# A MoE, attention, MoE layer on one core: three result buffers, spread weight chunks, an emptied dispatch buffer, and shared steps moved

### What is the reference?

```python
B, S, D = 4, 512, 256          # x; 2048 tokens, 16 heads of 128, 16 experts, 2 per token
x = x + 0.5 * ffn(layernorm(x))
x = x + attn(layernorm(x))     # weights are codes * scales of blocks of 32 rows
x = x + 0.5 * ffn(layernorm(x))
def ffn(h):
    logits = h @ router_w.T
    w, idx = top_k(softmax(logits), 2); w = w / sum(w)
    shared = silu(h @ shared_gate_w) * (h @ shared_up_w) @ shared_down_w   # 256 wide
    routed = sum of w * (silu(h @ gate_w[e]) * (h @ up_w[e])) @ down_w[e]  # 128 wide, over both experts e
    return shared + routed
```

### Which lines change?

Results get three buffers instead of two, with six semaphores instead of four. Nine chunks of weights instead of 11 are split ahead of the first FFN's tiles, the other nine with pairs 0 to 6. The second dispatch buffer is emptied region by region during attention, and FFN 2 has no fills. There, three shared steps stand ahead of the tiles and one behind. GpSimd and ScalarE make second copies of half of FFN 2's rows; the scatter for the second expert reads these and no longer waits for the first expert's. Tables, the reading of the tile words, some additions and some waits move. What is shown is the core of the diff.

```diff
-PRE_CHUNKS = 11
-
-EARLY = (2, 2)
+PRE_CHUNKS = 9
+WITH_PAIR = (2, 2, 1, 1, 1, 1, 1)
+
+CHUNK_AT = {2: 9, 3: 10, 4: 11, 6: 12, 8: 13, 10: 14, 12: 15, 14: 16, 15: 17}
+
+RESULTS = 3
+
+EARLY = (2, 3)
 FIRST_PRE = 3
 SECOND_PRE = 9
-
-FILLS_FIRST = (NE, 12)
...
-        m.sg = Pw[:, 4 * D:4 * D + 2 * S].rearrange("p (j n) -> p j n", j=2)
-        m.dnb = Pw[:, 0:2 * 2 * D].rearrange("p (b n) -> p b n", b=2)
-        m.sgr = Pw[:, 4 * D:4 * D + 4 * P].rearrange("p (b j n) -> p b j n", b=2, j=2)
-        m.hr = Pw[:, 4 * D + 4 * P:4 * D + 8 * P].rearrange("p (b j n) -> p b j n", b=2, j=2)
+        m.sg_first = Pw[:, 4 * D:4 * D + 2 * S].rearrange("p (j n) -> p j n", j=2)
+        c = Carver(Pw)
+        m.dnb = c.cut(RESULTS * 2 * D).rearrange("p (b n) -> p b n", b=RESULTS)
+        m.hr = c.cut(4 * P).rearrange("p (b j n) -> p b j n", b=2, j=2)
...
+        m.rows_2 = Rw[:, 0:2 * QB * ROW].rearrange("p (t d) -> p t d", t=2 * QB)
...
+def shared_place(m, f, k):
+    if k < 2 * EARLY[f]:
+        return m.sg_first[:, k % 2].rearrange("p (i d) -> p i d", i=2)
+    return m.sg_later[:, k % 2]
...
-    def fills(f):
-
-        sp.wait_ge(s[f"frow{f}"], 1)
+    sp.dma_start(m.xs_dram[0][SPARE:XROWS, :], t["empty"]).then_inc(s["pads"], 16)
+
+    def fills():
+
+        sp.wait_ge(s["frow0"], 1)
         for e0 in range(0, NE, 8):
             _, at = nc.values_load_multi_w_load_instructions(
                 m.frow[0:1, e0:e0 + 8], engines=[SP_ENGINE], min_val=0, max_val=XROWS - P)
-            for e, v in enumerate(at, e0):
-                yield
-                sp.dma_start(m.xs_dram[f][bass.ds(v, P), :], t["empty"])\
-                    .then_inc(s[f"fill{f}" if e < FILLS_FIRST[f] else "fill_on"], 16)
-
-    def tile_loads(f, more_fills):
+            for v in at:
+                sp.dma_start(m.xs_dram[0][bass.ds(v, P), :], t["empty"]).then_inc(s["fill0"], 16)
+
+    def empty_region(e):
+
+        rows = m.xs_dram[1][e * REGION:min((e + 1) * REGION, XROWS), :].rearrange("(a p) d -> a p d", p=P)
+        sp.dma_start(rows, t["empty"].unsqueeze(0).broadcast_to([rows.shape[0], P, ROW])).then_inc(s["empty"], 16)
+
+    def tile_loads(f):
         sp.wait_ge(s[f"toff{f}"], 1)
-        sp.wait_ge(s["pads"], 32)
-        sp.wait_ge(s[f"fill{f}"], 16 * FILLS_FIRST[f])
+        if f == 0:
+            sp.wait_ge(s["pads"], 16)
+            sp.wait_ge(s["fill0"], 16 * NE)
         for half in ("scat_a", "scat_b"):
             sp.wait_ge(s[half], 16 * 2 * QB * (f + 1))
         sp.wait_ge(s["scat_2"], 16 * NT * (f + 1))
@@ -340,16 +361,12 @@
             _, at = nc.values_load_multi_w_load_instructions(
                 m.toff[0:1, i0:i0 + 8], engines=[SP_ENGINE], min_val=0, max_val=XROWS - P)
             for i, v in enumerate(at, i0):
-                if f == 0 and i >= 2 and i % 2 == 0 and PRE_CHUNKS + i // 2 - 1 < NCHUNK:
-                    chunk(PRE_CHUNKS + i // 2 - 1)
-                if i == FILLS_FIRST[f] < NE:
-
-                    sp.wait_ge(s["fill_on"], 16 * (NE - i))
+                if f == 0 and i in CHUNK_AT:
+                    chunk(CHUNK_AT[i])
                 if i >= NT:
                     sp.wait_ge(s["r_xt"], NPAIR * f + i // 2 - NT // 2 + 1)
-                    sp.wait_ge(m.res[i % 4], RES_F * f + 16 * ((i - NT) // 4 + 1))
+                    sp.wait_ge(m.res[i % (2 * RESULTS)], RES_F * f + 16 * ((i - NT) // (2 * RESULTS) + 1))
                 sp.dma_start(m.rows[:, i % NT, :], m.xs_dram[f][bass.ds(v, P), :]).then_inc(m.xs_in[i % NT], 16)
-                next(more_fills, None)
...
-    f0 = fills(0)
-    for _ in range(FILLS_FIRST[0] + 1):
-        next(f0, None)
-    for c in range(9, PRE_CHUNKS):
-        chunk(c)
-    tile_loads(0, f0)
+    fills()
+    tile_loads(0)
...
+            e = (n - PARTS_G - HG) // 2
+            if n % 2 and e <= NE:
+                empty_region(e)
...
-    f1 = fills(1)
-    for _ in range(FILLS_FIRST[1] + 1):
-        next(f1, None)
-    tile_loads(1, f1)
+    tile_loads(1)
...
+        tiles = slice(QB * q, QB * q + QB)
+        rows = m.rows[:, tiles, :]
+        copied = f == 1 and q >= 2
+        second = m.rows_2[:, QB * (q - 2):QB * (q - 1), :] if copied else rows
         if f == 0:
             pool.wait_ge(s["xn_act0"], QB * (q + 1) - 2)
             pool.wait_ge(s["xn_dve0"], 2)
-        elif q == QB - 1:
-            pool.wait_ge(s["xn_act1"], 2)
-            pool.wait_ge(s["xn_dve1"], 2)
-        place_of_results(f, 0, slice(QB * q, QB * q + QB))
-        if f == 0:
             pool.wait_ge(s["pos0"], q + 1)
-        elif q >= 2:
-            pool.wait_ge(s["pos1"], q - 1)
         else:
-            pool.wait_ge(s["posp"], q + 1)
+            marked(rows, 0, tiles)
+            if copied:
+                marked(second, 1, tiles)
+                pool.wait_ge(s["pos1"], q - 1)
+            else:
+                pool.wait_ge(s["posp"], q + 1)
+            if q == QB - 1:
+                pool.wait_ge(s["xn_act1"], 2)
+                pool.wait_ge(s["xn_dve1"], 2)
         for k in range(TOPK):
+            if k == 1 and f == 1 and q == QB - 1:
+                pool.wait_ge(s["xn2"], QB)
             for half in range(2):
-                tiles = range(QB * q + 2 * half, QB * q + 2 * half + 2)
-                if k == 1:
-
-                    pool.wait_ge(s[("scat_a", "scat_b")[half]], 32 * n)
-                    place_of_results(f, 1, slice(tiles[0], tiles[0] + 2))
-                for i in tiles:
+                first = ("scat_a", "scat_b")[half]
+                if k == 1 and not copied:
+
+                    pool.wait_ge(s[first], 32 * (QB * f + q + 1))
+                    n = QB * q + 2 * half
+                    marked(m.rows[:, n:n + 2, :], 1, slice(n, n + 2))
+                for i in (2 * half, 2 * half + 1):
+                    n = QB * q + i
                     nc.gpsimd.indirect_dma_start(
-                        out=m.xs_dram[f], out_offset=bass.IndirectOffsetOnAxis(ap=m.pos[:, k, i:i + 1], axis=0),
-                        in_=m.rows[:, i, :], in_offset=None)\
-                        .then_inc(s["scat_2" if k else ("scat_a", "scat_b")[half]], 16)
+                        out=m.xs_dram[f], out_offset=bass.IndirectOffsetOnAxis(ap=m.pos[:, k, n:n + 1], axis=0),
+                        in_=(second if k else rows)[:, i, :], in_offset=None)\
+                        .then_inc(s["scat_2" if k else first], 16)
...
-                in_=m.dnb[:, i // 2 % 2, (i % 2) * D:(i % 2 + 1) * D], in_offset=None, bounds_check=last_row,
-                oob_is_err=False).then_inc(m.res[i % 4], 16)
+                in_=m.dnb[:, i // 2 % RESULTS, (i % 2) * D:(i % 2 + 1) * D], in_offset=None, bounds_check=last_row,
+                oob_is_err=False).then_inc(m.res[i % (2 * RESULTS)], 16)
...
+    pool.wait_ge(s["empty"], 16 * (NE + 1))
     scatter(1, 0)
     normalize(2)
+    st.link(nc.gpsimd.tensor_copy(m.rows_2[:, 0:QB, 0:D], m.rows[:, 2 * QB:3 * QB, 0:D]))
...
+    def second_rows(q, dst):
+        for i in range(QB):
+            n = QB * q + i
+            nc.scalar.activation(dst[:, i, 0:D], X[:, n, :], ACT.Identity, bias=m.rstd[:, 1, n:n + 1],
+                                 scale=m.rstd[:, 0, n:n + 1]).then_inc(s["xn2"], 1)
...
-                wait(act, s["r_h"], NPAIR * f + p - 1)
+                wait(act, s["r_ht"], NPAIR * f + p - 1)
                 gate = bank[2 + b][:].rearrange("p (j n) -> p j n", j=2)[:, :, 0:FE]
-                nc.scalar.activation(m.sgr[:, b], gate, ACT.Silu).then_inc(s["r_silu"], 1)
-                if f == 0:
-                    split_hi(1)
+                nc.scalar.activation(m.hr[:, b], gate, ACT.Silu).then_inc(s["r_silu"], 1)
+                if f == 0 and p < len(WITH_PAIR):
+                    split_hi(WITH_PAIR[p])
...
-                b = p % 2
+                b = (p - 2) % RESULTS
                 act.wait_ge(s["r_dn"], NPAIR * f + p - 1)
                 for j in range(2):
-                    wait(act, m.res[2 * b + j], RES_F * f + 16 * ((p - 2) // 2))
-                nc.scalar.activation(m.dnb[:, b, :], bank[6 + b][:], ACT.Copy).then_inc(s["r_ev"], 1)
+                    wait(act, m.res[2 * b + j], RES_F * f + 16 * ((p - 2) // RESULTS))
+                nc.scalar.activation(m.dnb[:, b], bank[6 + p % 2][:], ACT.Copy).then_inc(s["r_ev"], 1)
...
+    second_rows(3, m.rows_2[:, QB:2 * QB, :])
...
-    free_rows(0, CNT)
     split_lo(1)
+    counted(0, CNT)
+    free_rows()
+    tables_expert()
+    tables(0)
     shared_h(0, 0)
-    tables_expert()
     shared_h(0, 1)
-    shared_h(0, 2)
-    tables(0)
-    shared_h(0, 3)
-    shared_add(0, 0)
-    for step in range(2, EARLY[0]):
+    for step in range(1, EARLY[0]):
         shared_h(0, 2 * step)
+        shared_add(0, step - 1)
         shared_h(0, 2 * step + 1)
-        shared_add(0, step - 1)
     split_lo(PRE_CHUNKS - 6)
...
+    positions(1, 2, K0)
     y_add(UNITS // 4 - 1)
     dve.wait_ge(s["y_add"], UNITS // 4)
     st.settle()
```

(129 more changed lines are left out.)

### What does the profiler show before the change?

One profiled execution on the slowest core, in us unless ns is written; L12 is line 12 of the kernel. 1 busy time (PEld: TensorE's weight loads), 2 busy tenths in 40 slices (PEclk: granted clock), 3 DMA queues, 4 the chain that ended last, 5 costly groups with the idle time before them and its releaser, 6 DMA issues.

```text
span 1261.1 us, 20720 instructions
## 1 busy us (share of the span) xinstructions
PE 1117.5 (89%) x6360; PEld 963.1 (76%) x6360; DVE 857.4 (68%) x1837; ACT 719.9 (57%) x1485; POOL 371.0 (29%) x458
## 2 busy tenths in 40 slices
PE   5748994699999999999999999999999999748885
PEld 4638874588888887888888888888888877647874
DVE  7455334688877777777877777787777778643426
ACT  5225442467676676676767666676767666414431
POOL 2703565520004255400144330124001043233550
PEclk9968996899999999999999999999999999978997
DMA  4545435120004113400022430011000032735425
GB/s 167 181 152 162 123 103 156 44 68 1 2 16 138 40 38 113 148 21 2 17 64 76 151 93 1 10 33 51 1 1 1 1 116 71 273 103 153 127 74 200
DMA packets 58602, 103.76 MB, mean 82 GB/s; under 512 B 12756, under 2 KB 41819, under 8 KB 57952
## 3 DMA queue, kind: packets, MB, share of 16 engines
q1 hardware_dynamic: 50816, 85.60, 21.9%
q0 software_dynamic: 7680, 16.84, 3.8%
HBM read 70.89 MB, written 40.16 MB: 88 GB/s over the span
## 4 chain that ended last, share of the span: by engine, by line
PE 74%; DVE 7%; ACT 5%; issue 4%; another core or an unknown queue 4%; DMA 3%; SPq 2%; POOL 1%; DVEq 0%; ACTq 0%
PE bank L1327 14%; PE bank L1329 14%; PE bank L1328 14%; PE bank L1546 9%; PE bank L1554 4%; PE bank L1556 4%; PE bank L1555 4%; PE bank L1571 2%; PE bank L1573 2%; PE bank L1572 2%; PE bank L1418 1%; PE bank L1338 1%; DMA work<-xs_dram 1%; SPq L329 1%
## 5 line engine op out<-in xcount | busy, mean ns | idle before, releaser
L1327 PE MATMUL bank<-R 128*128 128x512 f32 (+2 forms) x1056 | 408.8, 387 | 63.0 <-DVE X L996 22.9
L1329 PE MATMUL bank<-R 128*128 128x512 f32 (+2 forms) x1056 | 384.6, 364 | 1.7 <-issue 1.7
L1328 PE MATMUL bank<-R 128*128 128x512 f32 (+2 forms) x1056 | 385.4, 365 | 0.7 <-issue 0.7
L1327 PEld LDWEIGHTS bank<-R 128*128 128x128 f32 x1056 | 209.5, 198 | 104.9 <-issue 43.9
L1329 PEld LDWEIGHTS bank<-R 128*128 128x128 f32 x1056 | 209.3, 198 | 30.4 <-issue 1.2
L1328 PEld LDWEIGHTS bank<-R 128*128 128x128 f32 x1056 | 210.3, 199 | 24.9 <-issue 2.3
L1142 DVE TENSOR_REDUCE mx<-bank 128x1 f32<-128x512 f32 x256 | 174.5, 691 | 61.4 <-PE bank L1329 59.6
L736 ACT ACTIVATE work<-bank,mx 128x512 f32<-128x512 f32 x256 | 175.5, 690 | 59.1 <-DVE mx L1142 57.4
L1135 DVE SCALAR_TENSOR_TENSOR R<-bank,bias,R 128x512 fp32r<-128x512 f32 x192 | 143.7, 748 | 73.4 <-ACT R L730 71.9
L747 ACT ACTIVATE R<-bank 128x512 fp32r<-128x512 f32 x256 | 139.4, 597 | 66.2 <-PE bank L1546 65.7
L1155 DVE TENSOR_TENSOR R<-bank,R 128x512 fp32r<-128x512 f32 x256 | 167.6, 679 | 1.9 <-ACT R L747 1.0
(11 more groups left out here) (125 smaller groups left out, 1550.7 us busy)
## 6 DMA issues: line engine op xcount, KB each, us to landing
work<-in_ffn_w SPq DMA_DIRECT2D x34, 384.0 KB, 4.6
work<-xs_dram SPq DMA_DIRECT2D x96, 128.5 KB
w_dram<-work SPq DMA_DIRECT2D x16, 768.0 KB, 4.0
R<-w_dram SPq DMA_DIRECT2D x16, 768.0 KB
work<-in_codes SPq DMA_DIRECT2D x64, 128.0 KB
work<-in_scales SPq DMA_DIRECT2D x256, 32.0 KB
R<-y_dram SPq DMA_DIRECT2D x10, 512.0 KB, 7.3
xs_dram<-in_empty SPq DMA_DIRECT2D x34, 128.5 KB, 2.6
```

Of the source, the lines that this page charges most:

```text
L1327: nc.tensor.matmul(out, ah, bh, start=(i == 0 and first), stop=False)
L1328: nc.tensor.matmul(out, ah, bl, start=False, stop=False)
L1329: last = nc.tensor.matmul(out, al, bh, start=False, stop=(i == n - 1))
```

### How long did it take before?

| | us |
|---|---|
| median of 3 runs | 1257.0 (1254.78 to 1262.41) |
| the profiled execution | 1262.94 |
| its span | 1261.1 |
| TensorE busy | 1117.5 (89%) |
| VectorE busy | 857.4 (68%) |
| ScalarE busy | 719.9 (57%) |
| GpSimd busy | 371.0 (29%) |

### What was expected?

It took the tile loops as partly bound by waits for results to land before one of two buffers is free. Terms -8 - 6 - 5 + 4 - 8 = -23 us from 1257 gave 1234 us, range 1220 to 1248.

### Did it help?

The edit cost 80.3% of the run time.

The changed kernel takes 2267.27 us (median; 2261.14 to 2275.06) against 1257.96 us for the kernel before: 1.8027 times as long, 95% interval 1.798 to 1.8074. Its profiled execution has a span of 2271.3 us. In the table each ratio is to the kernel before as it was measured along with that row's kernel.

What follows compares the result with a forecast made beforehand.

Steps and rivals of the forecast that it cites:

- Attention between them keeps its work.: Attention, between the two FFNs: its work stays as it was; no term in the sum.
- strongest counter-case: Whole kernel about 1264 us: third step's 8 us moves ahead, loops stay, 36 MB delays weight parts; no chance of its own.
- The three result buffers, 14 us off the two loops: Both FFN tile loops: a third buffer gives each landing a pair more time; 8 us off the first, 6 the second.
- the excess over the best pair: Both tile loops: about 3.5 and 3.7 us a pair against 2.8 undisturbed; about half taken as gain.
- its 8 us: First FFN's tile loop: the time the third result buffer saves, 8 us.
- its 6 us: Second FFN's tile loop: the time the third result buffer saves, 6 us.
- The first FFN's tiles 5 us earlier: Ahead of the first FFN's tiles: earlier tile words and only nine chunks ahead, 5 us less.
- The second FFN's tiles 4 us later: Ahead of the second FFN's tiles: third shared step overfills the gap, ScalarE's second copy delays the router; about 4 us later.
- The tail 8 us shorter, the combinations one behind the other: Behind the second loop: one shared step goes, four combinations of 3.4 us each can follow each other; 8 us less.
- a gain of 4: Third shared step, second FFN: tiles about 4 us later, against 8 us less of the tail.

### Why was the prediction wrong?

The main cause of the outcome is the emptying of the second dispatch buffer, by its shape. Each region is one DMA of 17 tiles of 128 rows, and the trace shows it at work as on one DMA engine of the 16: its 68 packets of 32,896 bytes run one after the other, 1.22 us each, with a DMA share of 0.08 to 0.09 of 16. The next region is issued 84.16 us later, which makes 2,236,928 bytes in that time, 26.6 GB/s. The weight parts of attention stand behind it in the same queue, so GpSimd waits up to 83.3 us at a time for scales of 32 KB, and TensorE for GpSimd. Attention grows from 855.6 to 1862.8 us. Added alone to the kernel before, this emptying gave 2267.8 us (one execution); with fills in its place the changed kernel took 1263.8 us; and with each region issued as 16 tiles and 1 tile, bytes and order the same, 1267.4 us, with attention at 857.0 us. So it is the shape of the transfer, not its volume.

The Trainium skill has the rule, in "DMA: Bandwidth & Descriptors", section "Why a DMA increments its semaphore by 16 and not by 1": a copy is spread over the largest number of engines, up to 16, that divides the slowest dimension (of a size other than 1) of both sides. By that rule 17 gives one engine and 16 gives sixteen, and the runs agree: packets one at a time and 84.16 us from region to region for 17 tiles in one DMA, and 10.1 us to landing for 16. The same page of the Trainium skill, section "Specifications", gives about 27 GiB/s for one engine, which is 29.0 GB/s; the 26.6 GB/s measured here is 8% less.

- **"Attention between them keeps its work."** This is the step that failed. The work stayed, but the sum gave 36 MB of new traffic in attention's own queue no price. Its strongest counter-case, 1264 us in all, named this traffic but had no term that was the traffic's own. By its bytes alone it looks cheap: 36 MB at the 273 GB/s of the busiest slice before would be an estimated 130 us, and the DMA engines were 16% busy (50 GB/s) through the 856 us of attention. How many engines one such transfer gets was not asked, and no row of before could show it, since every DMA of a tile's rows there has 128 as its outer dimension. At the 26.6 GB/s that 17 got, the same bytes take over 1300 us.
- **The three result buffers, 14 us off the two loops.** Wrong in sign as the change has them, and wrong about the wait. They carry a fault of their own: the load of tile i waits on semaphore i mod 6 for the result that frees its row buffer, that of tile i - 16, and 16 mod 6 is 4. For a third of the tiles the load waits for the result of tile i - 12, two pairs later, and the loads behind it queue up. (For the other two thirds the count asks for tile i - 18, a pair less than the buffer needs; only the order of the loads covers these.) With the emptying spread (each region as 16 tiles and 1), TensorE waits 14.4 and 10.0 us for loads in the two loops. Put on the right semaphore, the wait for loads falls to 5.1 us in the first loop and vanishes in the second, and the kernel goes from 1267.4 to 1255.5 us. Two buffers give 1256.2 us, so with the wait mended the third buffer is worth 0.7 us, inside the intervals, and not 14. The landing of results did not limit the loops: with two buffers ScalarE waits 3.7 and 4.6 us for it, with three and the mended wait not at all and 0.9 us, and the last result leaves at nearly the same distance from the first tile (the table has it). The prediction priced that wait by the excess over the best pair, 17 and 21 us in 24 pairs; its 8 us are half of the one, its 6 us less than a third of the other. From the first tile to the last result that GpSimd sends, in one profiled execution each:

| | first loop, us | second loop, us |
|---|---|---|
| before (two buffers) | 97.8 | 94.7 |
| emptying spread, three buffers, wait on i mod 6 | 108.2 | 95.6 |
| the same, wait on the own result | 102.7 | 91.7 |
| the same as the second row, two buffers | 104.0 | 91.8 |

- **The first FFN's tiles 5 us earlier.** Not shown. They start at 86.29 us instead of 91.44, but the kernel with the emptying alone, whose first FFN is that of before, starts them at 85.33 us, and five kernels with the changed first FFN start them between 78.44 and 86.35 us. TensorE's wait of 7.04 us before its first tile became one of 2.77 us, with two more for loads, 1.46 and 1.99 us, behind it.
- **The second FFN's tiles 4 us later.** Close, at 6 us, but it was the third step that made it so: with an emptied buffer there was no gap left for that step to fill. From the transposition of the last tokens to the first tile it took 1135.99 - 1094.02 = 42.0 us before, 2146.11 - 2097.88 = 48.2 us in the changed kernel, 49.1 us with the emptying spread, and 34.9 us with two shared steps. With two steps the rest of the change starts the tiles 7 us earlier than before; the third step takes that back and 7 us more, 14.1 us in all. What the second copy of the rows costs there was not measured.
- **The tail 8 us shorter, the combinations one behind the other.** Mis-sized. The first combination starts 21.8 us before the end of the span before (1239.26 of 1261.1) and 19.8 us with three steps: 2 us. The last shared step's VectorE work still lies between the combinations, and the first of them now waits 6.3 us for the load of the results. With two steps ahead instead of three the kernel took 1254.2 us instead of 1267.4, so the third step was a loss of 13.2 us where the prediction booked a gain of 4.

With the emptying spread the rest of the change moves the kernel by less than 1%: it holds two losses, of 12 us for the wait and 13 us for the third step, each measured alone, and by the intervals each known to some 5 us. The kernel with both mended wasn't run, so whether the two add up, and how much they hide of what the other parts give, stays open. Where the first FFN's tiles begin varies between executions: in the profiled execution of the kernel that empties a region as 16 tiles and 1 (1257.62 us, 10 below its median) they had begun some 8 us earlier than in that of the kernel with fills, by the same code. What varies there stays open, and the sizes above are taken from medians or within one FFN.

### What carries over to other kernels?

Price every new transfer by the engines that carry it, and not by its bytes alone: look at the outermost dimension (here 17 against 16), make it a multiple of 16, and check in the trace that the DMA share rises with it. A transfer that nobody waits for still delays all that stands behind it in its queue, so idle time in the middle of a kernel is only free if the queue there is. When a count of buffers or semaphores changes, check each index that was taken modulo the old count, and see in the timeline that each wait ends just after the event it is meant for. Start times of one profiled execution each can differ by more than the gain that is looked for (here by 6 us with the same code), so a few us need medians.

### What was not expected of the hardware?

One at a time, the packets of 32,896 bytes moved the emptied tiles of 128.5 KB from DRAM to DRAM, 1.22 us each, at 26.6 GB/s over the 84.16 us of a region; spread over the engines the same packets took 1.38 us each and were started 33 ns apart (medians). While the long transfer ran, SyncE itself was held: one issue of codes behind it took 31.54 us to go through, where it took 0.42 us in the kernel before, so SyncE could not go on to its next instruction either. TensorE's granted clock was 0.50 to 0.58 in stretches of 84 to 86 us with TensorE busy for 15 us or not at all, at or near the lower of its two levels (1.2 of 2.4 GHz), and 1.00 through the 857 us of attention with the emptying spread, where TensorE was busy for 837 us.
